# The low-rank part of the last layer: the direction picked from undivided logits, the rows multiplied unweighted, the softmax weight applied as a factor in the residual add, the base product separate

## The reference, cut to the part that changes

Four residual layers run on `x` (2 x 512 tokens of 128 numbers): two cross-attentions, a mixture of 8 experts, and the layer below, which takes the layer-normed stream.

## Time and profile before

| what | value |
|---|---|
| median of three runs | 216.76 us (216.54 to 216.82) |
| the profiled execution's own time | 216.55 us, of which the span is 214.7 us |
| TensorE matmuls busy | 202.3 us, 94% of the span, granted clock 1.0 |
| VectorE, ScalarE, GpSimd busy | 133.7, 88.4, 52.0 us |
| last matmul of the expert layer begins its group of 16 | 182.29 us |
| last add to `X` begins | 211.99 us |
| one weighted add of a 128x128 tile (L737) | 344 ns |
| ten dummy matmuls back to back (L1270, from 201.26 us) | 2.55 us |

### The profile page before, as it was taken

The page is one execution under the profiler, slowest core; times in us unless marked ns, Lnnn a source line. Parts: engine busy times, 40 slices in busy tenths (PEclk is TensorE's granted clock), DMA queues, the critical chain, the costliest instruction groups (busy, mean ns, idle before and its releaser), DMA issues.

```text
span 214.7 us, 3857 instructions
## 1 busy us (share of the span) xinstructions
PE 202.3 (94%) x1463; PEld 165.7 (77%) x1463; DVE 133.7 (62%) x422; ACT 88.4 (41%) x149; POOL 52.0 (24%) x57
## 2 busy tenths in 40 slices
PE   7989999969999999999989999998999998999983
PEld 5736553335799999999988999887899897766762
DVE  2698768396988878635612816821563671585883
ACT  2275666574334434433383343284234237014010
POOL 2235995007942007400000111110020130101110
PEclk9999999999999999999999999999999999999999
DMA  6996033000000000000000000000000000000001
GB/s 187 383 382 252 2 95 103 0 0 3 0 3 2 0 3 3 0 3 0 3 0 0 3 0 0 3 2 0 27 0 2 3 0 0 27 0 0 2 0 49
DMA packets 4988, 8.27 MB, mean 39 GB/s; under 512 B 413, under 2 KB 3178, under 8 KB 4714
## 3 DMA queue, kind: packets, MB, share of 16 engines
q1 hardware_dynamic: 4394, 7.33, 9.7%
q10 hardware_dynamic: 576, 0.71, 1.2%
HBM read 7.51 MB, written 0.52 MB: 37 GB/s over the span
## 4 chain that ended last, share of the span: by engine, by line
PE 61%; DVE 6%; ACT 5%; issue 3%; POOL 1%; ACTq 0%; POOLq 0%; DVEq 0%
PE PS L1191 24%; PE PS L1176 7%; PE PS L1177 7%; PE PS L1180 7%; DVE PTs L766 2%; PE PS L1270 2%; ACT L413 2%; PE PS L1223 2%; PE PS L1231 1%; PE PS L947 1%; PE PS L1217 1%; PE PS L1202 1%; ACT Pn L413 1%; PE PS L1265 1%; PE PS L1039 1%
## 5 line engine op out<-in xcount | busy, mean ns | idle before, releaser
L396 ACT ACTIVATE H<-PS 128x512 f32<-128x512 f32 x64 | 38.0, 597 | 74.7 <-PE PS L1180 74.4
L1191 PE MATMUL PS<-W2s,H 128*128 128x128 f32 x512 | 68.4, 277 | 0.0
L1191 PEld LDWEIGHTS PS<-W2s,H 128*128 128x128 f32 x512 | 62.5, 192 | 1.7 <-ACT H L396 0.8
L1176 PE MATMUL PS<-Zhi,W1hi 128*128 128x256 f32 x128 | 41.2, 322 | 1.0 <-ACT H L396 1.0
L1180 PE MATMUL PS<-Zlo,W1hi 128*128 128x256 f32 x128 | 36.0, 282 | 0.0
L1177 PE MATMUL PS<-Zhi,W1lo 128*128 128x256 f32 x128 | 36.0, 281 | 0.0
L235 POOL TENSOR_TENSOR rstd<-ve,mhalf 128x2 f32<-128x2 f32 x12 | 8.4, 698 | 98.4 <-DVE ve L499 98.4
L737 DVE SCALAR_TENSOR_TENSOR X<-PS,gate,X 128x128 f32<-128x128 f32 x64 | 19.4, 344 | 15.6 <-PE PS L1191 15.3
L1176 PEld LDWEIGHTS PS<-Zhi,W1hi 128*128 128x128 f32 x128 | 24.4, 191 | 2.2 <-issue 2.2
L1177 PEld LDWEIGHTS PS<-Zhi,W1lo 128*128 128x128 f32 x128 | 24.4, 190 | 0.0
L1180 PEld LDWEIGHTS PS<-Zlo,W1hi 128*128 128x128 f32 x128 | 24.1, 188 | 0.0
(11 more groups left out here) (166 smaller groups left out, 300.6 us busy)
## 6 DMA issues: line engine op xcount, KB each, us to landing
Wst<-up SPq DMA_DIRECT2D x8, 256.0 KB, 5.9
W2s<-down SPq DMA_DIRECT2D x2, 1024.0 KB, 11.5
C1s<-c SPq DMA_DIRECT2D x1, 749.0 KB, 7.8
W1s<-w SPq DMA_DIRECT2D x1, 581.0 KB, 9.1
X<-x SPq DMA_DIRECT2D x2, 256.0 KB, 4.6
out<-X SPq DMA_DIRECT2D x4, 128.0 KB, 1.8
C0s<-c ACTq DMA_DIRECT2D x1, 356.0 KB, 6.5
ctx<-ctx SPq DMA_DIRECT2D x1, 308.0 KB, 6.7
```

The source lines that it names most:

```text
L396: nc.scalar.activation(H[:, u % NH, :], PS[:, u % 2, :], ACT.Silu).then_inc(silu_ok, 1)
L1176: nc.tensor.matmul(to, hi, Zhi[:, columns_of(q)], start=(i == 0), stop=False)
L1191: last = nc.tensor.matmul(PS[:, 2 + n % NY, t * P:(t + 1) * P], H[:, u % NH, i * SQ + t * P:i * SQ + (t + 1) * P], W2s[:, e, 2 * pair + i, :],
```

```diff
@@ -49,7 +49,7 @@
...
 W1, W1W = columns(("r", E), ("q", D), ("qrot", D), ("k", D), ("krot", D), ("v", HD1), ("o", D), ("rms", 1),
-                  ("pd", PROJ + RSUM), ("base", D), ("up", D), ("bp", PROJ), ("sim", E1 * PROJ), ("temp", 1))
+                  ("pd", PROJ + RSUM + E1), ("base", D), ("up", D), ("bp", PROJ), ("sim", E1 * PROJ), ("temp", 1))
@@ -174,6 +174,7 @@
...
         LAST = (5, 5, 5, 4)
+        UP = (5, 5, 5, 7)
         ROUTES = (slice(0, 2), slice(2, 4), slice(4, 8))
@@ -472,9 +473,9 @@
...
             turned_copy(3, 1)
+            gated_down_copy(2)
             low_rank_exp(2)
             zt_copy(3, 3)
-            gated_down_copy(2)
             low_rank_exp(3)
@@ -651,6 +652,11 @@
...
                                              sims[:, :].unsqueeze(2).broadcast_to([P, E1, PROJ]), ALU.mult))
+                start = W1["pd"].start
+                link(nc.vector.tensor_tensor(simq[:, :, :], W1s[:, start:start + PROJ].unsqueeze(1).broadcast_to([P, E1, PROJ]), simn[:, :, :], ALU.mult))
+                link(nc.vector.reduce_sum(W1s[:, W1["pd"].stop - E1:W1["pd"].stop], simq[:, :, :], AX.X))
+                link(nc.vector.tensor_tensor(simq[:, :, :], W1s[:, W1["bp"]].unsqueeze(1).broadcast_to([P, E1, PROJ]), simn[:, :, :], ALU.mult))
+                nc.vector.reduce_sum(offset[:, :], simq[:, :, :], AX.X).then_inc(g_ok, 1)
@@ -774,49 +780,60 @@
...
 
-            def project(q):
+            def projected(q):
+                return PS[:, PD[q], SQ:SQ + TQ * (PROJ + RSUM + E1)].rearrange("p (t c) -> p t c", t=TQ)
+
+            def lengths(q):
 
...
                 ts = quarter(q)
-                got = PS[:, PD[q], SQ:SQ + TQ * (PROJ + RSUM)].rearrange("p (t c) -> p t c", t=TQ)
-                link(nc.vector.tensor_tensor(pj[:, ts, :], got[:, :, 0:PROJ], W1s[:, W1["bp"]].unsqueeze(1).broadcast_to([P, TQ, PROJ]), ALU.add))
-                link(nc.vector.tensor_tensor(sq[:, :, 0, :], pj[:, ts, :], pj[:, ts, :], ALU.mult))
-                link(nc.vector.reduce_sum(ss[:, ts], sq[:, :, 0, :], AX.X))
+                link(nc.vector.tensor_tensor(pj[:, ts, :], projected(q)[:, :, 0:PROJ], W1s[:, W1["bp"]].unsqueeze(1).broadcast_to([P, TQ, PROJ]), ALU.add))
+                link(nc.vector.tensor_tensor(sq[:, :, :], pj[:, ts, :], pj[:, ts, :], ALU.mult))
+                link(nc.vector.reduce_sum(ss[:, ts], sq[:, :, :], AX.X))
                 nc.vector.tensor_scalar_max(ss[:, ts], ss[:, ts], 1e-24).then_inc(pss_ok, 1)
-                nc.vector.tensor_copy(dn[:, ts, :], got[:, :, PROJ:PROJ + RSUM])
-
-            def match(q):
+
+            def choose_one(q):
 
                 ts = quarter(q)
-                link(nc.vector.tensor_tensor(sq[:, :, :, :], pj[:, ts, :].unsqueeze(2).broadcast_to([P, TQ, E1, PROJ]),
-                                             simn[:, :, :].unsqueeze(1).broadcast_to([P, TQ, E1, PROJ]), ALU.mult))
-                link(nc.vector.reduce_sum(lg[:, ts, :], sq[:, :, :, :], AX.X))
-
-            def margins(q):
-                ts = quarter(q)
-                dve.wait_ge(prn_ok, q + 1)
-                link(nc.vector.tensor_tensor(lg[:, ts, :], lg[:, ts, :], bc4(rn[:, ts]), ALU.mult))
+                dve.wait_ge(g_ok, 1)
+                link(nc.vector.tensor_tensor(lg[:, ts, :], projected(q)[:, :, PROJ + RSUM:], offset[:, :].unsqueeze(1).broadcast_to([P, TQ, E1]), ALU.add))
                 link(nc.vector.reduce_max(mx[:, ts], lg[:, ts, :], AX.X))
-                nc.vector.tensor_tensor(ex[:, ts, :], lg[:, ts, :], bc4(mx[:, ts]), ALU.subtract).then_inc(d_ok, 1)
-
-            def choose_one(q):
-
-                ts = quarter(q)
+                nc.vector.tensor_tensor(ex[:, ts, :], lg[:, ts, :], bc4(mx[:, ts]), ALU.subtract)
                 link(nc.vector.tensor_tensor(eq[:, ts, :], lg[:, ts, :], bc4(mx[:, ts]), ALU.is_equal))
...
                 link(nc.vector.tensor_tensor(eq[:, ts, :], eq[:, ts, :], bc4(mx[:, ts]), ALU.is_equal))
-
+                nc.vector.tensor_tensor(dn[:, ts, :].rearrange("p t (e r) -> p t e r", e=E1),
+                                        projected(q)[:, :, PROJ:PROJ + RSUM].rearrange("p t (e r) -> p t e r", e=E1),
+                                        eq[:, ts, :].unsqueeze(3).broadcast_to([P, TQ, E1, RMAX]), ALU.mult).then_inc(gd_ok, 1)
+
+            def margins(q):
+                ts = quarter(q)
+                dve.wait_ge(gd_ok, q + 1)
+                dve.wait_ge(prn_ok, q + 1)
+                nc.vector.tensor_tensor(ex[:, ts, :], ex[:, ts, :], bc4(rn[:, ts]), ALU.mult).then_inc(d_ok, 1)
+
+            def weights_one(q):
+                ts = quarter(q)
                 dve.wait_ge(ex_ok, q + 1)
...
                 link(nc.vector.reciprocal(lw[:, ts], lw[:, ts]))
-                link(nc.vector.tensor_tensor(eq[:, ts, :], eq[:, ts, :], bc4(lw[:, ts]), ALU.mult))
-                parts = dn[:, ts, :].rearrange("p t (e r) -> p t e r", e=E1)
-                nc.vector.tensor_tensor(parts, parts, eq[:, ts, :].unsqueeze(3).broadcast_to([P, TQ, E1, RMAX]), ALU.mult).then_inc(gd_ok, 1)
+
+            def base_residual(q):
+                dve.wait_ge(base_ps, q + 1)
+                if q < NQ - 1:
+                    dve.wait_ge(f_ps, q + 1)
+                at = SQ * (q < NQ - 1)
+                link(nc.vector.tensor_tensor(X[:, quarter(q), :], PS[:, LAST[q], at:at + SQ].rearrange("p (t d) -> p t d", d=D),
+                                             X[:, quarter(q), :], ALU.add))
 
...
                 dve.wait_ge(f_ps, q + 1)
-                add_to_x(q, LAST[q], 0)
+                for k in range(TQ):
+                    t = q * TQ + k
+                    last = nc.vector.scalar_tensor_tensor(X[:, t, :], PS[:, UP[q], k * P:(k + 1) * P], lw[:, t:t + 1], X[:, t, :],
+                                                          ALU.mult, ALU.add)
+                last.then_inc(x_ok[q], 1)
@@ -881,17 +898,18 @@
...
                 q1_low(p)
-                project(r)
+                lengths(r)
                 gated(E * m + 2)
...
                 gated(E * m + 3)
-                match(r)
+                choose_one(r)
+                gated(E * m + 4)
                 margins(r)
-                gated(E * m + 4)
-                choose_one(r)
                 gated(E * m + 5)
+                weights_one(r)
                 gated(E * m + 6)
+                base_residual(r)
                 finish(r)
@@ -906,19 +924,21 @@
...
             norm_apply(3, 2)
-            project(2)
+            lengths(2)
             normalise1(3)
-            match(2)
+            choose_one(2)
             residual1(3)
...
             norm_apply(3, 3)
-            choose_one(2)
-            project(3)
-            match(3)
+            weights_one(2)
+            base_residual(2)
+            finish(2)
+            lengths(3)
+            choose_one(3)
             margins(3)
-            choose_one(3)
-            finish(2)
+            base_residual(3)
+            weights_one(3)
             finish(3)
@@ -1240,7 +1260,8 @@
...
                 pe.wait_ge(zt_ok[q], 3)
-                w = PROJ + RSUM
+                pe.wait_ge(g_ok, 1)
+                w = PROJ + RSUM + E1
                 for t in range(TQ):
@@ -1253,8 +1274,10 @@
...
 
+                at = SQ * (q < NQ - 1)
                 for t in range(TQ):
-                    nc.tensor.matmul(PS[:, LAST[q], t * P:(t + 1) * P], ZT[:, q * SQ + t * P:q * SQ + (t + 1) * P], W1s[:, W1["base"]], start=(t == 0), stop=False)
+                    last = nc.tensor.matmul(PS[:, LAST[q], at + t * P:at + (t + 1) * P], ZT[:, q * SQ + t * P:q * SQ + (t + 1) * P], W1s[:, W1["base"]], start=True, stop=True)
+                last.then_inc(base_ps, 1)
@@ -1262,7 +1285,7 @@
...
                 for t in range(TQ):
-                    last = nc.tensor.matmul(PS[:, LAST[q], t * P:(t + 1) * P], gdT[:, t * P:(t + 1) * P], W1s[0:RSUM, W1["up"]], start=False, stop=(t == TQ - 1))
+                    last = nc.tensor.matmul(PS[:, UP[q], t * P:(t + 1) * P], gdT[:, t * P:(t + 1) * P], W1s[0:RSUM, W1["up"]], start=True, stop=True)
                 last.then_inc(f_ps, 1)
@@ -1342,14 +1365,15 @@
...
             out1_proj(3)
-            keep_clock(10)
+            keep_clock(2)
+            gated_down_rows(2)
+            keep_clock(2)
+            last_product(2)
+            keep_clock(4)
             transposes(3, 3)
...
             base_product(3)
-            gated_down_rows(2)
-            keep_clock(2, 1)
-            last_product(2)
             keep_clock(6, 1)
@@ -1416,7 +1440,7 @@
...
               o=(0, a["L1_xattn_out_w"].reshape(D, D)), rms=(0, a["L1_xattn_rms_scale"][:, None]),
-              pd=(0, np.concatenate([a["L1_ffn_Wp"].T, downs], 1)), base=(0, a["L1_ffn_W"].T), up=(0, ups),
+              pd=(0, np.concatenate([a["L1_ffn_Wp"].T, downs, np.zeros((D, E1), f4)], 1)), base=(0, a["L1_ffn_W"].T), up=(0, ups),
```

(16 more changed lines are left out.)

## The result

The changed kernel takes 215.80 us (median of 20 runs, 215.01 to 216.63) against 216.62 us of the kernel before (20 runs, 216.06 to 217.77). The ratio is 0.9964, with a 95% interval of 0.995 to 0.9978: faster by 0.36%, or 0.8 us.

A forecast was written before the change was run, and what follows sets the result against it. The prediction took the tail to set the end, through VectorE's short linked instructions in quarter 3's low-rank part. Its terms, 0.8 + 0.3 - 1.8 = -0.7 us, gave 216.0 us, range 215.4 to 216.6.

The forecast's parts named there:

- The shorter path: Quarter 3's low-rank part, VectorE from the projections to the end of the gated rows: 4.14 us becomes 2.35, saving 1.8 us.
- the two passes over 256 columns: VectorE, quarter 3's low-rank part: two passes of 0.42 us each leave the path from projections to gated rows.
- The two weighted adds in place of one: End of the tail: the last add of 0.42 us becomes two weighted adds, about 0.7 us, 0.3 us back.
- The new order of the tail: Quarter 2's choice ahead of quarter 3's residual: residual 0.5 us late, quarter 3's transposes on TensorE 0.8 us late.
- The expert stages: VectorE has idle gaps of 2 us and more there, so the extra columns and adds cost nothing.
- The way to the other side: Tail: with two of ten dummies left, TensorE's granted clock falls and pieces take twice as long, about 218.3 us; slower: 0.07.

## Why the prediction was right, and by how much its terms missed

The main cause: in the low-rank part of the last of the four quarters, VectorE has the gated rows, the low-rank numbers multiplied by the choice, ready 2.33 us after it starts to add the bias to the projections, and before it took 4.14 us. The choice no longer waits for the inverse length that GpSimd computes, and the softmax weight comes at the very end as a factor. With that quarter's arithmetic put back alone, in the new order of the tail, the kernel took 217.64 us; the changed kernel takes 215.80, the kernel before 216.62, and 216.71 where it ran beside the experiments.

- The shorter path. The prediction had 4.14 us become 2.35. The trace shows 2.33. Both halves were needed: dividing the logits ahead of the choice alone gave 216.92 us, with a wait of 0.88 us for GpSimd; multiplying the weight into the rows alone gave 216.52 us. One item on the prediction's list of what leaves this path weighed little by itself: the two passes over 256 columns ran beside the power on GpSimd, and with them gone and the division still ahead of the choice, the multiply by the inverse length started 1.88 us after the bias add, before 2.05. A step on 8 elements took 0.15 to 0.17 us and a pass over 256 elements 0.41 to 0.42 us, so a short step's time is nearly all fixed. The Trainium skill, page "VectorE: DVE Perf Modes", section "The TRN2 errata — SBUF-src ops pay a fixed extra latency per instruction", gives (N+151)/0.96 ns for an add of N fp32 numbers a partition; as an estimate that makes 166 ns for 8 and 424 ns for 256, and the traces agree with their 0.15 to 0.17 and 0.41 to 0.42 us.
- The two weighted adds in place of one. The prediction gave them 0.7 us for 0.42, 0.3 us back. The pair took 0.61 us, which is 0.19 more. From the end of the gated rows to the end of the last add the path grew from 2.08 to 2.34 us, so by 0.26; the other 0.07 stands between the start of the last up product and the first of the two adds (0.81 us, before 0.74), where the prediction had nothing. So this term came close partly by luck. With a single plain add put back that gap is 0.82 us, so it is not the second add; its cause is open.
- The new order of the tail. The prediction had the attention residual of the last quarter 0.5 us late behind the choice of the quarter ahead of it, and the transposes of the last quarter's normed rows 0.8 us late behind TensorE's queue. Measured from VectorE's first statistics behind the expert layer, a mark that both traces have, they are 0.43 and 0.78 us late, and the bias add behind them 0.73. Without the four dummy matmuls ahead of the transposes the kernel took 215.47 us in six runs, whose times overlap with the changed kernel's, and in its trace the bias add came 0.27 us earlier; what was left, 0.46 us, is the choice ahead of the residual, which starts 0.46 us late there (17.05 us behind the mark, before 16.59).
- The sum was then -0.7 us; by the traces it is 0.73 + 0.26 - 1.81 = -0.82, and the medians differ by 0.82. The step that was a little off is the price of the order and of the second add, 1.1 us in the prediction and 0.99 measured. The forecast started from 216.76 us, the median of three runs; over 20 runs the kernel before has 216.62, so 0.14 us of what lies between forecast and result comes from the starting point.
- The expert stages. The prediction let the extra columns and adds there cost nothing. The stretch from the expert layer's first product to its last group of products is 126.39 us, before 126.38.
- The way to the other side was a fall of TensorE's clock, for want of dummies. It did not come: in the trace of the changed kernel the granted clock is 1.00 to the end of the last product at 210.49 us, and falls to half only after it. With four dummies fewer still it was 1.00 to the last product as well. So the 218.3 us that the prediction gave for a fall were not put to the test.

## What to carry to other kernels

In a chain of tiny dependent instructions, count steps and hand-overs, not elements: an argmax does not change when all its entries are multiplied by the same positive number, and a weight that is one number a row can be applied behind a product as well as ahead of it. Such factors, with the power, the exponential and the reciprocal that make them, can then run beside the products. Before finishing an earlier part sooner, look at whose instructions it is put in front of: here the new order took back 0.73 us of 1.81, 0.27 of it by four dummy matmuls without which the clock stayed at 1.00 in the trace taken.

## What the runs showed of the hardware that was not expected

- The start of the program differs from one execution to the next by more than the effect studied here. The fourteen opening dummies took 5.06 to 6.24 us in six traces, and the first real product began at 6.35 to 8.55 us, in two of them after waiting 1.0 and 1.4 us for a DMA transfer of weights. Spans of single profiles therefore say little on 0.8 us; distances from a mark inside the tail gave the medians' differences from the kernel before to 0.25 us, for the changed kernel and the four variants of it. What sets the length of the opening dummies is not shown.
- A VectorE step of 8 elements that waits for the one ahead of it starts 0.20 us after it; one that does not wait starts 0.08 us after it (207.77 and 207.85 us in the trace of the changed kernel). So 0.12 of the 0.20 us are the wait for the step ahead.
- The power on GpSimd over 128x2 numbers took 0.87 us in the last quarter of the two kernels that run the passes over 256 columns beside it (the kernel before, and the one with the old arithmetic put back), and 0.70 us there in the other four. What in the passes lengthens it was not tested.
- No product ran at half clock: the granted clock fell behind the last one. The rows of the changed kernel, by stretch, with the granted clock in the third column from the end.

```profile
208.00:210.00 2.00, 0.99 (x6) 0.34 (x5) 1.56 (x9) 0.58 (x2) 0.31 (x1) 1.00 0.00 0
210.00:211.00 1.00, 0.48 (x4) 0.29 (x3) 0.41 (x2) 0.00 (x0) 0.00 (x0) 0.97 0.00 0
211.00:212.00 1.00, 0.00 (x0) 0.00 (x0) 0.20 (x1) 0.00 (x0) 0.00 (x0) 0.50 0.00 0
```
